# Opening PSUM sums ahead of their last operands, with finer steps in a new order, in a two-layer attention and expert kernel

### What is the reference?

```python
x = x + L0_xattn(layernorm(x), ctx)      # one-key self-attention, 8-head attention to 32 context rows, feed-forward 512
x = x + L0_ffn(layernorm(x))             # 8 experts of 128, top 2
x = x + L1_xattn(ctx, layernorm(x), mask)  # queries from x; keys and values from ctx and x, 8 heads of 64, l2-normed
x = x + L1_ffn(layernorm(x))             # 32 experts of 64, grouped top 6, and a shared one
```

```python
# L0_xattn; diag keeps only the token itself, so the self-attention is v of that token
sa = v @ sa_out_w.T + sa_out_b
x = _ln(tgt + sa, ln1_g, ln1_b)
a = softmax(qh @ kh.T / sqrt(16)); ca = (a @ vh) @ mha_out_w.T + mha_out_b
x = _ln(x + ca, ln2_g, ln2_b)
ff = relu(x @ lin1_w.T + lin1_b) @ lin2_w.T + lin2_b
return _ln(x + ff, ln3_g, ln3_b)
# L0_ffn
h = maximum(einsum('nd,edh->neh', xf, w1) + b1, 0.0); eo = einsum('neh,ehd->ned', h, w2) + b2
out = einsum('ne,ned->nd', comb, eo)
# L1_xattn
q, k = l2norm(q) * q_scale, l2norm(k) * k_scale
sim = where(full_mask, q @ k.T * 8.0, -max); out = layer_norm((softmax(sim) @ v) @ Wo, ln_o_w, ln_o_b)
```

### What was edited?

Sums in PSUM are opened by the operands that are there first. The products with the biases and with the residual become steps of their own (`scores_first`, `ca_first`, `lin2_first`, `out_first`), which may stand earlier in TensorE's order than the operands that end the sum; the fold keeps its bias last, as `fold_add`. A bias of both tiles is one product instead of two; where there is no bias, a product of zeros opens both tiles. Steps that did both tiles, four chunks or gate and up together are split (`lin1/k`, `q_rows/k`, `k_rows/k`, `v_rows/k`, `k_norm/k`, `probs_turn/k`, `gate/k` and `up/k`, `attn/k` and `values/k`), with the same work. All four orders are written anew. The idle products go from 31 entries with 158 products, and 15 more inside `other.lin1`, to 24 entries with 148. The diff, cut to its core (of the orders, the stretches that hold the steps above):

```diff
 PE_ORDER = """
-    set.idle/22/0 set.fold_w set.fold_bias own.x_turn set.context_kv set.idle/4/1 own.fold set.idle/6/0
-    set.query_keys set.idle/5/0 other.x_turn set.idle/2/0 own.n1_turn set.idle/1/1 other.fold own.scores
-    set.ctx_turn set.value_out set.idle/14/0 other.n1_turn set.idle/6/0 other.scores own.probs_turn
-    set.idle/3/0 own.ca set.idle/13/0 other.probs_turn set.idle/3/0 other.ca own.n2_turn set.ctx_rows1
-    own.lin1 set.idle/1/4 other.n2_turn set.idle/4/5 own.lin2 set.idle/2/0 set.ctx_turn1 other.lin1
-    set.idle/1/0 own.y_turn set.idle/5/1 own.hidden/0 own.gate0 other.lin2 own.hidden/1 own.hidden/2 own.out/0
...
-    late.attn/14 late.attn/15 late.attn/16 late.attn/17 set.idle/3/0 late.attn/18 late.wo_first set.idle/3/2
-    late.wo set.idle/27/2 late.z_turn set.idle/4/0 late.route set.idle/4/0 late.gate_up/0 late.gate_up/1
-    set.idle/2/0 late.gate_up/2 late.gate_up/3 set.idle/1/0 late.shared late.gate_up/4 set.idle/3/0
+    set.idle/26/0 set.fold_w set.fold_bias set.context_kv own.x_turn set.idle/4/1 own.fold own.fold_add
+    set.query_keys set.idle/8/0 other.x_turn set.idle/4/0 own.n1_turn other.fold other.fold_add
+    own.scores_first own.scores own.ca_first set.idle/14/0 other.n1_turn set.ctx_turn other.scores_first
+    set.idle/4/0 other.scores own.probs_turn set.value_out other.ca_first set.idle/4/0 own.ca set.idle/5/0
+    other.probs_turn set.idle/5/0 other.ca own.n2_turn set.ctx_rows1/0 own.lin1/0 own.lin1/1 own.lin1/2
+    own.lin1/3 set.ctx_rows1/1 set.idle/2/4 own.lin2_first own.lin2 other.n2_turn set.idle/6/0 other.lin1/0
+    other.lin1/1 set.idle/3/0 set.ctx_turn1 other.lin1/2 set.idle/7/0 other.lin1/3 set.idle/1/0 own.y_turn
+    own.out_first/0 other.lin2_first own.hidden/0 own.gate0 other.lin2 own.hidden/1 own.out/0 own.out_first/1
...
+    late.attn/16 late.values/14 late.turn_group/0 late.values/15 late.values/16 late.wo_first
+    late.turn_group/1 set.idle/3/2 late.wo set.idle/27/2 late.z_turn set.idle/4/0 late.route set.idle/4/0
+    late.gate/0 late.up/0 late.gate/1 late.up/1 set.idle/2/0 late.gate/2 late.up/2 late.up/3 late.gate/3
+    set.idle/1/0 late.up/4 late.shared late.gate/4 late.comb1_turn late.gate/5 late.up/5 late.weights/1
...
 POOL_ORDER = """
-    own.x_stats other.x_stats own.fold set.ctx_stats other.fold own.ca other.ca set.context_kv set.ctx_unit
-    set.ctx_scaled own.n1_norm set.value_out set.split/3 own.lin2 set.b2_parts own.n3_norm set.split/4
...
+    own.x_stats other.x_stats own.fold set.ctx_stats other.fold set.context_kv own.ca own.n1_norm
+    other.n1_norm other.ca set.ctx_unit set.ctx_scaled set.split/3 own.lin2 own.n3_norm set.split/4
...
 DVE_ORDER = """
-    other.out/0 other.out/1 own.lat_turn other.out/2 other.out/3 own.q_rows own.k_rows own.q_unit/0
-    own.k_low/0 own.k_low/1 other.out/4 own.q_unit/1 own.q_low/0 other.out/5 own.q_low/1 own.k_norm
...
+    own.q_unit/0 own.k_low/0 own.k_low/1 other.out/4 own.q_unit/1 own.q_low/0 own.k_norm/0 own.q_low/1
+    own.k_norm/1 other.out/5 own.q_turn/0 own.q_turn/1 other.out/6 other.out/7 other.moe_back other.lat_norm
...
-                def rows_product(src, weights, ready, bias=None):
+                def open_rows(bias=None):
+
+                    both_tiles = bank(h, RS)[:, 0:SH].rearrange("p (t c) -> p t c", t=NT)
+                    if bias is None:
+                        mm(bank(h, RS)[:, 0:SH], still[:, 0:P], still[:, :], start=True, stop=False)
+                    else:
+                        mm(both_tiles, ones[:, :], bias.unsqueeze(1).broadcast_to([P, NT, P]), start=True, stop=False)
+
+                def first_rows(src, bias=None):
+
+                    open_rows(bias)
+                    for t in range(NT):
+                        mm(bank(h, RS)[:, tile(t)], src[:, tile(t)], ident, start=False, stop=False)
+
+                def rows_product(src, weights, ready):
...
+                elif name == "scores_first":
+                    pe.wait_ge(qk_ready, 2)
+                    pe.wait_ge(bias_rows_ready, QUERY_ROW)
+                    mm(bank(h, SA).rearrange("p (t c) -> p t c", t=NT), ones[:, :],
+                       QUERY_B.unsqueeze(1).broadcast_to([P, NT, H0 * M]), start=True, stop=False)
...
+                elif name == "ca_first":
+                    pe.wait_ge(feat_ready[h], 2)
+                    first_rows(feat[:, h, :])
...
-                        if h == OTHER and HIDDEN[h][j] == SA:
-                            set_up("idle", 15, 2)
-                            pe.wait_ge(kc_ready, 1)
...
+                elif name == "lin2_first":
+                    pe.wait_ge(feat_ready[h], 3)
+                    pe.wait_ge(bias_rows_ready, LIN2_ROW)
+                    pe.wait_ge(hid_dve[h], (HIDDEN[h].index(RS) + 1) // 2)
+                    first_rows(feat[:, h, :], LIN2_B)
                 elif name == "lin2":
 
-                    pe.wait_ge(bias_rows_ready, LIN2_ROW)
-                    rows_product([feat[:, h, :]] + [hT[:, h, j, :] for j in range(FC)],
-                                 [ident] + [W("lin2T", j) for j in range(FC)],
-                                 {0: [(hid_dve[h], FC // 2)], 1: [(hid_act[h], FC // 2)]}, LIN2_B)\
-                        .then_inc(prod_psum[h], 1)
+                    rows_product([hT[:, h, j, :] for j in range(FC)], [W("lin2T", j) for j in range(FC)],
+                                 {0: [(hid_dve[h], FC // 2), (hid_act[h], FC // 2)]}).then_inc(prod_psum[h], 1)
...
                 elif name == "k_norm":
-                    for t in range(NT):
-                        dve.wait_ge(sqk_ready[h], t + 1)
-                        v.tensor_reduce(ssk[:, h, t, :], heads(sqk[:, h, t, :]), AX.X, ALU.add).then_inc(ssk_ready[h], 1)
+                    dve.wait_ge(sqk_ready[h], k + 1)
+                    v.tensor_reduce(ssk[:, h, k, :], heads(sqk[:, h, k, :]), AX.X, ALU.add).then_inc(ssk_ready[h], 1)
```

More of the change, by code:

```diff
@@ new lines @@
+    own.out_first/0 other.lin2_first own.hidden/0 own.gate0 other.lin2 own.hidden/1 own.out/0 own.out_first/1
+    own.hidden/2 own.out/1 own.out_first/2 own.hidden/3 own.out/2 own.out_first/3 own.hidden/4 own.hidden/5
+    own.out/3 own.hidden/6 own.out_first/4 own.out/4 own.out_first/5 own.out/5 own.hidden/7 other.y_turn
+    own.out_first/6 own.out/6 own.out_first/7 own.out/7 other.hidden/0 other.gate0 other.out_first/0
+    other.hidden/1 other.out_first/1 other.out/0 other.hidden/2 other.out/1 other.hidden/3 own.lat_turn
@@ new lines @@
+    other.hidden/4 other.out_first/2 other.out/2 other.out_first/3 other.out/3 set.idle/1/1 own.q_rows/0
+    own.q_rows/1 own.k_rows/0 other.out_first/5 other.out_first/4 own.k_rows/1 other.hidden/5 other.out/4
+    own.v_rows/0 other.hidden/6 own.k_turn/0 other.out/5 own.v_rows/1 own.k_turn/1 own.q_turn/0 set.idle/6/2
+    own.q_turn/1 other.hidden/7 other.out_first/6 other.out_first/7 other.out/6 set.idle/4/2 other.out/7
+    late.attn/0 late.attn/1 set.idle/3/0 late.attn/2 other.lat_turn late.attn/3 late.values/1 late.attn/4
@@ new lines @@
+    other.k_rows/0 other.k_rows/1 late.values/2 late.attn/5 other.v_rows/0 late.values/3 late.attn/6
+    other.v_rows/1 late.values/4 other.k_turn/0 other.k_turn/1 late.attn/7 late.values/5 late.attn/8
+    late.values/6 late.values/7 late.attn/9 late.values/8 late.attn/10 late.attn/11 late.values/9 late.attn/12
+    late.values/10 late.attn/13 late.values/11 late.attn/14 late.values/12 late.attn/15 late.values/13
+    late.attn/16 late.values/14 late.turn_group/0 late.values/15 late.values/16 late.wo_first
@@ new lines @@
+    late.down/3 late.down/4 late.gate/10 late.up/10 late.gate/11 late.weights/8 late.weights/9 late.down/5
+    late.gate/12 late.weights/10 late.up/11 late.gate/13 late.up/12 late.gate/14 late.down/6 late.down/7
+    late.gate/15 late.up/13 late.down/8 late.down/9 late.weights/11 late.weights/12 late.up/14 late.up/15
+    late.weights/13 late.down/10 late.gate/16 late.up/16 late.down/11 late.weights/14 late.down/12
+    late.weights/15 late.down/13 late.down/14 late.weights/16 late.down/15 late.turn_back late.down/16
@@ L132 @@
 """
 ACT_ORDER = """
[L135 to L148, removed]
+    own.x_turn set.query_keys/0 other.x_turn set.query_keys/1 own.n1_turn own.scores other.n1_turn
+    set.ctx_turn own.probs_turn/0 other.scores own.probs_turn/1 other.probs_turn/0 other.probs_turn/1
@@ new lines @@
+    own.n2_turn set.ctx_rows1 own.lin1/0 own.lin1/2 set.split/0 set.split/3 other.n2_turn set.ctx_scaled
+    other.lin1/0 other.lin1/2 set.split/4 own.y_turn set.split/1 set.split/5 own.hidden/0 own.hidden/1
+    own.hidden/2 own.hidden/3 own.hidden/4 own.hidden/5 set.split/6 own.hidden/6 own.hidden/7 other.y_turn
+    set.split/7 other.hidden/0 other.hidden/1 set.split/2 other.hidden/2 other.hidden/3 own.lat_turn
+    own.q_rows/0 own.q_rows/1 other.hidden/4 own.k_rows/0 own.k_rows/1 other.hidden/5 own.k_high/0
@@ new lines @@
```

(99 more changed lines are left out.)

228 lines of the change are left out of this document (93 added, 135 removed).

### What does the profiler show before the change?

How to read it: one execution, slowest core, us unless ns; L and a number is a source line. 1 busy time by engine, 2 the same in 40 slices (tenths; PEclk the granted TensorE clock), 3 DMA queues, 4 the chain that set the end, 5 groups by cost and what they waited for, 6 DMA issues and landing times.

```text
span 134.0 us, 2611 instructions; the slowest of 8 cores (131.2 to 134.0 us)
## 1 busy us (share of the span) xinstructions
PE 126.1 (94%) x946; PEld 102.0 (76%) x946; DVE 83.1 (62%) x283; ACT 73.3 (55%) x151; POOL 51.9 (39%) x74
## 2 busy tenths in 40 slices
PE   6599999999999999998999999999999799999992
PEld 4376778867869888747776779899998577887881
DVE  5477996768783988889993281100343765379751
ACT  2111333148429477869956699867836086633210
POOL 3214100249825539438194049600571538600000
PEclk9968999999999999999999999999999999999999
DMA  5899999910000000000000000000000000000001
GB/s 89 235 246 367 324 369 269 332 49 0 5 0 1 0 0 7 2 2 0 0 5 0 0 0 5 0 0 0 0 0 5 0 0 0 7 0 2 0 0 39
DMA packets 2239, 7.91 MB, mean 59 GB/s; under 512 B 561, under 2 KB 1249, under 8 KB 1842
## 3 DMA queue, kind: packets, MB, share of 16 engines
q1 hardware_dynamic: 1888, 7.64, 18.6%
q10 hardware_dynamic: 338, 0.10, 0.3%
HBM read 7.61 MB, written 0.13 MB: 58 GB/s over the span
## 4 chain that ended last, share of the span: by engine, by line
PE 66%; DVE 12%; POOL 11%; DMA 4%; issue 3%; ACT 2%; SPq 0%; DVEq 0%; POOLq 0%
PE PS L703 10%; PE PS L513 6%; PE PS L813 5%; PE PS L645 4%; DMA s_slab<-slab 4%; PE PS L568 4%; PE PS L659 4%; PE PS L505 4%; PE PS L507 4%; PE PS L506 4%; POOL s_nnk L1081 3%; PE PS L756 2%; PE PS L757 2%; PE PS L494 2%; PE PS L591 2%
## 5 line engine op out<-in xcount | busy, mean ns | idle before, releaser
L513 PE MATMUL PS<-s_still 128*128 128x256 f16 x173 | 26.5, 291 | 1.0 <-DVE s_still L1478 1.0
L513 PEld LDWEIGHTS PS<-s_still 128*128 128x128 f16 x173 | 18.0, 107 | 4.4 <-DVE s_still L1478 1.0
L1066 POOL TENSOR_TENSOR s_rstd<-s_mv,s_mhalf 128x2 f32<-128x2 f32 x12 | 8.6, 715 | 26.9 <-DVE s_mv L1256 26.8
L965 ACT ACTIVATE s_pr<-PS,s_shift,s_rnk 128x256 f32<-128x256 f32 x32 | 16.3, 569 | 3.1 <-PE PS L757 3.0
L703 PEld LDWEIGHTS PS<-s_vt,s_pr 128*128 128x128 f32 x128 | 15.8, 191 | 1.2 <-ACT s_pr L965 0.2
L703 PE MATMUL PS<-s_vt,s_pr 128*128 128x65 f32 x128 | 16.5, 272 | 0.0
L1060 POOL TENSOR_TENSOR s_gbuf<-s_gbuf 128x512 f16<-128x512 f32 (+1 forms) x9 | 10.4, 1156 | 4.3 <-ACT s_gbuf L839 3.9
L994 ACT ACTIVATE s_er<-PS 128x256 f32<-128x256 f32 x17 | 6.5, 383 | 8.3 <-PE PS L507 7.4
L1081 POOL TENSOR_TENSOR s_nnk<-s_ssk,s_mhalf 128x8 f32<-128x8 f32 x4 | 6.8, 1711 | 10.2 <-DVE s_ssk L1379 10.1
L645 PE MATMUL PS<-s_feat,s_slab 128*128 128x256 f32 x32 | 9.3, 388 | 0.6 <-ACT s_er L901 0.6
L1350 DVE SCALAR_TENSOR_TENSOR s_X<-PS,s_comb,s_X 128x128 f32<-128x128 f32 x32 | 9.2, 343 | 1.0 <-PE PS L659 0.9
(11 more groups left out here) (255 smaller groups left out, 294.4 us busy)
## 6 DMA issues: line engine op xcount, KB each, us to landing
s_gbuf<-slab SPq DMA_DIRECT2D x1, 2176.0 KB, 18.0
s_slab<-slab SPq DMA_DIRECT2D x1, 1360.0 KB, 20.7
s_slab<-slab SPq DMA_DIRECT2D x1, 1024.0 KB, 12.6
s_slab<-slab SPq DMA_DIRECT2D x1, 768.0 KB, 9.6
s_RW<-rows SPq DMA_DIRECT2D x1, 532.0 KB, 8.0
s_slab<-slab SPq DMA_DIRECT2D x1, 516.0 KB, 10.6
s_slab<-slab SPq DMA_DIRECT2D x1, 404.0 KB, 5.6
s_X<-x SPq DMA_DIRECT2D x2, 128.0 KB, 4.1
```

Of the source, the lines that this page charges most:

```text
L513: mm(PS[:, at, 0:SH], still[:, 0:P], still[:, :], start=True, stop=True)
L965: last = nc.scalar.activation(both(pr[:, k % SLOTS, :], j), both(SIM[SIM_BANK[k]], j), ACT.Exp, bias=shift[:, :], scale=rnk[:, hf, t, hd:h ...
```

### What were the times without the change?

| | |
|---|---|
| time, median of 3 | 135.54 us (134.42 to 136.22) |
| the profiled execution's own time | 135.8 us |
| span of its slowest core (core 2) | 134.0 us; all cores 131.2 to 134.0 |
| mean granted clock of TensorE, core 2 | 0.987 of full speed |
| busy: TensorE, its weight load | 126.1 us (94%), 102.0 us (76%) |
| busy: VectorE, ScalarE, GpSimd | 83.1 us (62%), 73.3 us (55%), 51.9 us (39%) |
| chain that ended last | TensorE 66%, VectorE 12%, GpSimd 11%, DMA 4%, ScalarE 2% |
| idle products (L513) | 173, 26.5 us busy, 291 ns mean |

### What did the forecast say?

TensorE was taken to bound most of the kernel, with gains where the chain passes through short latencies: 0.4 + 0.4 + 0.8 + 0.7 + 0.6 - 0.2 = 2.7 us, so 135.5 to 132.8 us, range 130.4 to 135.2.

### Did it help?

The kernel now needs 3.7% less time.

The changed kernel takes 130.30 us (median of 6 runs, 130.22 to 130.69), the kernel before 135.66 us (134.42 to 137.2, 6 runs): a ratio of 0.963, 95% interval 0.958 to 0.968. The ratio leaves out the run of 137.2 us, which fell into a slower state of the chip; without it the median before is 135.54 us.

A forecast was written before the change was run, and what follows sets the result against it.

The forecast's parts named there:

- no gap: Attention stretch, 80 to 100 us: TensorE bounds it and no product is taken out, so about 25 us stay.
- terms for scores: Scores: two bias products following the last operand, 0.12 us of chain each, go ahead in two halves; 0.4 us gained.
- cross-attention: Cross-attention sum: its two residual products, 0.44 us in a pair, move into a wait; 0.4 us gained.
- the feed-forward sum: Own half's feed-forward sum: residual and bias go ahead, GpSimd's addition moves to an idle time; 0.8 us gained.
- four products of zeros: Four new products that open sums, 0.11 us each, half of them on the chain; 0.2 us lost.
- GpSimd's addition: Part of the feed-forward term: the 0.69 us addition ahead of GpSimd's inverse root moves to an idle time.
- Key norms: Reduction before an expert's addition and a key or query part; GpSimd's powers start up to 1.1 us earlier; 0.7 us gained.
- Idle products: 158 in the order and 15 within a step become 148; three before the last attention item, three among late experts; 0.6 us.
- The way to the other side: Sums opened early or finer steps hold back in-order queues; half a microsecond in each of seven stages gives 139 us.

### Why the time fell by twice the forecast

The kernel went from 135.66 to 130.30 us. Of this, 4.4 us are a shorter path (123.25 to 118.83 us from the first weight product to the first output rows, as the median of the cores). The largest cause that was tried is TensorE's new order of scores and values in the attention, 1.5 us. The seven executions on record of the kernel before in which no core is 1 us longer than the median of its cores took 134.5 to 134.9 us, 4.2 to 4.6 more than the changed kernel, which agrees. The rest of the medians, 0.8 to 0.9 us, goes with cores of the kernel before that fell to half clock at the start, and that the changed kernel's four more idle products there largely protect.

- **Attention was ruled out as a place to gain.** The prediction read busy shares of 9.9 and 10 of 10 us as "no gap" and expected the stretch unchanged. It fell by 1.5 us, and with only TensorE's old order of scores and values put back the changed kernel took 131.96 us, 1.66 us more, 1.51 of them in this stretch by the trace. The step that failed is the reading: a product's recorded duration (273 ns) covers two and a half issue intervals (109 ns), so waits of 0.1 us between products are filled by the record of the one before. The chain of waits did show them: every second item's values took 0.94 instead of 0.84 us, and at one item TensorE stood for 0.35 us until ScalarE had emptied a bank. In the old order the values of item k-2 stand ahead of the scores of item k; in the new one the scores go first, which gives ScalarE's 1.14 us an item (two of 569 ns) a lead in a loop of 1.28 us.
- **The clock at the start was not in the sum.** In the profile before one core waited 1.63 us for its weights after its idle products had ended, ran at half clock until about 11 us, and came out 1.05 us behind. With 22 instead of 26 idle products the changed kernel took 132.8 to 133.2 us in three of four runs; in the profile of one of these, waits of 1.56 and 1.69 us were followed by half clock and cost 3.0 and 1.1 us, and cores with waits up to 0.91 us lost nothing. The mean clock of 0.987 in the table of the time before was the sign; the prediction passed over it. The Trainium skill, "TensorE: Matmul & The Clock Gate", section "HAM oscillation — how this bites in real kernels", tells of waits for a DMA, some 3 to 5 us long in its kernel, after which the products start cold. The trace agrees, with 0.50 of the clock after the wait, and here the waits were 1.56 to 1.84 us. Four more products make such cores rare and do not exclude them. A core with a clock below 0.99, or 3 us longer than the others, appears, where all cores are on record, in 12 of 24 executions with 22 idle products (9 of 20 of the kernel before, 3 of 4 of the changed one) and in 1 of 33 with 26 (1 of 11, 0 of 22). Half of those 12 have a core 3 us longer at a recorded clock of 1.000; no trace of one was kept, so its cause is not shown. In the kernel before the median gained nothing clear of the noise: the ratio with 26 was 0.997 (0.993 to 1.001).
- **Opening sums early: right in kind, wrong in place and size.** The terms for scores, cross-attention and the feed-forward sum (0.4, 0.4 and some 0.6 us) lay in the setup. With the openings put directly ahead of the sums' ends the kernel took 131.08 us, 0.78 us more: 0.18 in the setup, and nearly all the rest at one wait, where TensorE stands for ScalarE's copy of the own half's y features before the first expert. In the changed kernel three openings fill it, above all bias and residual of the other half's feed-forward sum, where the kernel before had five idle products. The own half's feed-forward residual is still on the chain with 0.45 us: its hidden rows were ready, so "ahead" gained nothing. The own half's share of the scores term was not tried, nor was the 0.2 us set against the gain for four products of zeros.
- **GpSimd's addition: nothing.** The rest of the feed-forward term (0.8 us in all) was the addition of 0.69 us moved off the queue ahead of an inverse root. Put back alone, the kernel took 130.33 us. In the changed kernel VectorE does a product of 0.69 us while the root is taken, and so a root 0.49 us later holds up nothing.
- **Key norms: 0.20 instead of 0.7 us.** With the reductions put back, together with six idle products (131.20 us in all), the turn of the other half's features and the first value products came 0.20 us later. The chain before ran through the norms, but TensorE has three score items in that time.
- **Idle products: 0.6 us as said, half of it by luck.** Three ahead of the last values and three among the late experts, put back into the changed kernel in that same run, cost 0.28 and 0.33 us. But the prediction had the first three as bridging nothing, and in the kernel before they stood in a real wait for ScalarE's last exponential: the last two groups of values took 2.21 us with them and 2.22 us in the old order without them. Only the new order made them superfluous.
- **The way to the other side did not come about.** The prediction feared most that the new residual product of the other half's feed-forward sum would hold up the own half's first expert. It did not: the first expert starts 31.13 us after the first weight product with it and 31.19 without, and this product is the one that gained most among the openings. The first expert's activation does come 2.36 us after the y features instead of 1.32, but for another reason: ScalarE's new order has two more copies of split weights, 0.52 us each, ahead of it. With the residual product moved away it is 2.36 us too.

By place, the 4.4 us are 2.2 before the query rows, 1.5 in the attention, 0.3 between the last values and the output product and 0.4 among the late experts. Of the first, the openings explain 0.76; 1.4 us lie in the remaining order there, with 19 idle products fewer behind the first weight product (15 in all, as the start has four more); no run took them apart, and their cause is open. In the attention the old order alone brings back all of the 1.5 us, and the 0.20 of the key norms and the 0.28 of the idle products are contained in it. The 0.3 us lie where three idle products no longer stand ahead of the turn that the output product needs; that is read from the two orders and the trace, not tried. Of the last, 0.33 are the three idle products.

### What carries over to other kernels?

A TensorE that is busy for 10 of 10 us may still wait for a tenth of a microsecond at every item: compare the intervals of equal groups in the chain of waits (0.84 and 0.94 us) before calling a stretch full, and in a loop of two engines try to give the producer its input ahead of the consumer's work. Look also at what another engine's order has changed: a product that TensorE seems to hold back can be late because ScalarE's list got longer. A wait on the chain of one kernel prices a change only if nothing else ends at the same time behind it; the setup's terms looked like 1.6 us, and the two runs that put most of them back found 0.18 and 0. With eight cores the metric is the slowest of them, so a bridge of idle products is judged by the latest landing and not by the usual one.

### What did the hardware show?

- One wait of 1.56 to 1.84 us without a product near the start was followed by half clock in all four cores seen with one (three in two kernels with 22 idle products ahead, one in a kernel with 26); waits of 1.35, 1.40 and 1.49 us in other profiles were not, nor was any shorter one. The loss was 1.0 to 1.1 us in three of the four and 3.0 us in one, whose low clock lasted from 7.6 to over 14 us.
- The idle products at the start run at 213 ns an interval at first, later at 109, and the switch comes at another moment on each core, or not at all among the idle products: 22 of them ended between 4.95 and 5.92 us, so what they bridge varies by a microsecond. The granted clock is recorded as 1.00 all that time, so a mean clock of 1.000 does not show that the start ran at full pace. Whether this explains the cores that were 3 us longer at a recorded 1.000 is open, as no trace of one was kept.
- From the first weight product on, most cores of one kernel reach the same point within 0.1 us (six of eight within 0.02 us at the first output rows in the run with 22 idle products), so that effects of 0.2 us can be read from one profile where the launch time's spread hides them.
